# A two-layer image kernel, second convolution stage: the 5x5 and a third of the 3x3 as banded matrices on row blocks read from DRAM

## The diff under test

The expanded channels 128 to 255 (the last third of the 3x3, and the 5x5) no longer stay on the chip. TensorE expands them nine strips ahead, ScalarE copies them out, and they are stored padded to a DRAM scratch (`t23`). Blocks of 18 or 20 rows of 5 to 7 channels are read back with rows and channels on the partitions, and multiplied with banded matrices, one per horizontal tap, in float32: 20 groups per 16 rows, 11 of them with five matmuls and 9 with three, each of 256 columns. The outcome is copied, stored to a second scratch (`d23`) and read back with channels on the partitions for the gate. VectorE's taps are left for the first 128 channels, on the partitions, as even and odd rows: 16 instructions of 128x1024 per strip. Each expansion is a pair of matmuls with 64 contracted rows, even rows of the image on partitions 0 to 63 and odd ones on 64 to 127, into two banks. The projection runs as products with 64 moving columns. The split of the input, the folded 5x5 matrices and their making in `set_up` are gone; the banded matrices are loaded at the head of the stage.

```diff
+def band_groups():
+
+    at = 0
+    order = [("5", 0), ("5", 1), ("3", 0), ("3", 1), ("5", 2), ("5", 3), ("3", 2), ("3", 3), ("5", 4), ("5", 5),
+             ("5", 6), ("5", 7), ("3", 4), ("3", 5), ("5", 8), ("5", 9), ("3", 6), ("3", 7), ("both", 0), ("3", 8)]
+    for kind, n in order:
+        first, count, rows, taps = {"5": (68 + 6 * n, 6, 20, 5), "3": (7 * n, 7, 18, 3), "both": (63, 5, 20, 5)}[kind]
+        yield first, count, rows, at, taps
+        at += 2 * PATCH * count * taps
...
+def band_matrices(dw3, dw5):
+
+
+
+    out = np.zeros((P, BAND_COLUMNS), np.float32)
+    kernels = np.concatenate([np.pad(dw3[2 * C:], ((0, 0), (1, 1), (1, 1))), dw5])
+    for first, count, rows, at, taps in BAND_GROUPS:
+        edge, size = (5 - taps) // 2, 2 * PATCH * count
+        for c in range(count):
+            for dx in range(taps):
+                for dy in range(taps):
+                    for y in range(2 * PATCH):
+                        out[rows * c + y + dy, at + size * dx + 2 * PATCH * c + y] = kernels[first + c, edge + dy, edge + dx]
+    return out
...
+    put("dw3", dw3[:2 * C].reshape(2 * C, 9))
+    put("ffn_in01", np.tile(fi[:2 * C].T, (2, 1)))
+    put("ffn_in23", np.tile(fi[2 * C:].T, (2, 1)))
+    put("ffn_outT", a["L0_conv_ffn_out_w"].T)
...
+
+    def window(s, o, tap):
+        i, dx = o + tap // 3, tap % 3
+        q, j = (1, i // 2) if i % 2 == 0 else (0, i // 2)
+        return t_sb[:, s % 2, q, j:j + QR, dx + 1:dx + 1 + W]
...
+                r = QR * (s % per_image)
+                if s >= 2:
+                    sp.wait_ge(s_t, t_index["narrow", s - 2, 2] + 1)
+                for q in range(2):
+                    sp.dma_start(zx_sb[image(q), s % 2, :, :].rearrange("p r x -> p (r x)"),
+                                 src[:, q, r + 1 - q:r + 1 - q + TR, :].rearrange("c r x -> c (r x)")
+                                 ).then_inc(zx_in.sem_of(s), 16)
...
+                    sp.wait_ge(s_t, t_index["wide", s - 2, 1] + 1)
+                sp.dma_start(zy_sb[:, s % 2, :, :].rearrange("p r x -> p (r x)"),
+                             src[:, :, r:r + QR, :].rearrange("c q r x -> (q c) (r x)")).then_inc(zy_in.sem_of(s), 16)
+
+            def store_wide(s):
+                sp.wait_ge(s_tc, t_index["wide", s, 1] + 1)
+                at = 2 + SR * (s % per_image)
+                for q in range(2):
+                    sp.dma_start(padded(s // per_image)[:, at + q:at + q + SR - 1:2, :], wide_sb[:, s % 2, q, :, :]
+                                 ).then_inc(wide_out.sem_of(s), 16)
...
+
+            def load_window(n):
+                b, (first, count, rows, _, _) = n // n_groups, BAND_GROUPS[n % n_groups]
+                if n % n_groups == 0:
+                    s = min(2 * b + 2, n_strips - 1)
+                    for k_last in range(max(s - 1, 0), s + 1):
+                        sp.wait_ge(wide_out.sem_of(k_last), wide_out.count(k_last))
+                if n >= NW:
+                    sp.wait_ge(s_toe, n - NW + 1)
+                at = 2 * SR * (b % bands_per_image) + (20 - rows) // 2
+                sp.dma_start(win_sb[0:count * rows, n % NW, :],
+                             padded(b // bands_per_image)[first:first + count, at:at + rows, :]
+                             ).then_inc(win_in.sem_of(n), 16)
+
+            def store_made(p):
+                sp.wait_ge(s_made, p + 1)
+                for j in range(2):
+                    b, (first, count, _, _, _) = (2 * p + j) // n_groups, BAND_GROUPS[(2 * p + j) % n_groups]
+                    at = 2 * SR * (b % bands_per_image)
+                    sp.dma_start(d23[b // bands_per_image].rearrange("c (r x) -> c r x", x=W)[
+                                     first:first + count, at:at + 2 * SR, :],
+                                 made_sb[0:2 * SR * count, p % ND, j, :]
+                                 ).then_inc(made_out.sem_of(p), 16)
+
+            def load_other(s):
+                for p in range(10 * (s // 2) + 10 - ND, 10 * (s // 2) + 10):
+                    sp.wait_ge(made_out.sem_of(p), made_out.count(p))
+                if s >= 2:
+                    sp.wait_ge(s_h, 2 * (s - 1))
+                at = SR * W * (s % per_image)
+                sp.dma_start(other_sb[:, s % 2, :, :].rearrange("p r x -> p (r x)"),
...
-            def conv(s, m):
-                i, dx = m // n_dx, m % n_dx
...
-                out = ps_five[i][:, :].rearrange("p (r x) -> p r x", x=W)
-                for j in range(3):
-                    n = n_dx * j + dx
-                    z = lambda t: t[:, s % 2, ROWS * i + j:ROWS * i + j + ROWS, dx:dx + W]
-                    first, end = dx == 0 and j == 0, dx == n_dx - 1 and j == 2
-                    pe.matmul(out, k.conv_hi[:, n, :], z(hi_sb), start=first, stop=False)
-                    pe.matmul(out, k.conv_hi[:, n, :], z(lo_sb), start=False, stop=False)
-                    last = pe.matmul(out, k.conv_lo[:, n, :], z(hi_sb), start=False, stop=end)
-                if dx == n_dx - 1:
-                    last.then_inc(s_five, 1)
...
+                if n > 0:
+                    pe.wait_ge(s_tc, n)
+                for q in range(2):
+                    last = pe.matmul(ps_t[q][:, 0:b - a], w("ffn_in01", image(q)),
+                                     zx_sb[image(q), s % 2, :, :].rearrange("p r x -> p (r x)")[:, a:b], start=True, stop=True)
+                last.then_inc(s_t, 1)
+
+            def expand_wide(s, c):
+                n = t_index["wide", s, c]
+                pe.wait_ge(zy_in.sem_of(s), zy_in.count(s))
+                if n > 0:
+                    pe.wait_ge(s_tc, n)
+                for q in range(2):
+                    last = pe.matmul(ps_t[q][:, :].rearrange("p (r x) -> p r x", x=W), w("ffn_in23", image(q)),
+                                     zy_sb[image(q), s % 2, 2 * c:2 * c + 2, 2:2 + W], start=True, stop=True)
+                last.then_inc(s_t, 1)
+
+            def band(n):
+                _, count, rows, at, taps = BAND_GROUPS[n % n_groups]
+                p, j, size = n // 2, n % 2, 2 * SR * count
+                pe.wait_ge(win_in.sem_of(n), win_in.count(n))
+                if j == 0 and p >= 2:
+                    pe.wait_ge(s_made, p - 1)
+                for dx in range(taps):
+                    x = dx + (5 - taps) // 2
+                    last = pe.matmul(ps_toe[p % 2][0:size, W * j:W * j + W],
+                                     bands_sb[0:count * rows, at + size * dx:at + size * dx + size],
+                                     win_sb[0:count * rows, n % NW, x:x + W], start=(dx == 0), stop=(dx == taps - 1))
+                last.then_inc(s_toe, 1)
...
                 for g in range(4):
-                    for part in range(2):
-                        last = pe.matmul(ps_y[:, P * g:P * g + P],
-                                         h_sb[:, part, 4 * half + g, :, :].rearrange("p y x -> p (y x)"), w(f"ffn_outT{part}"), start=(part == 0), stop=(part == 1))
+                    for m in range(2):
+                        last = pe.matmul(ps_y[:, P * g + C * m:P * g + C * m + C],
+                                         h_sb[:, n_windows * m + 4 * half + g, :, :].rearrange("p y x -> p (y x)"),
+                                         w("ffn_outT"), start=True, stop=True)
...
+            pe.wait_ge(s_bands, 16)
+            for r in rounds:
+                for m in range(n_slots):
+                    n = n_slots * (r + TOE) + m
+                    if m in (1, 3, 5) and 0 <= r + 1 < n_strips:
+                        expand_narrow(r + 1, m // 2)
+                    if 0 <= n < n_made:
+                        band(n)
+                    if m in (6, 8) and r + AHEAD < n_strips:
+                        expand_wide(r + AHEAD, m // 2 - 3)
...
+                for q in range(2):
+                    last = act.activation(t_sb[:, s % 2, q, :, :].rearrange("p r x -> p (r x)")[:, a:b], ps_t[q][:, 0:b - a],
+                                          ACT.Copy)
+                last.then_inc(s_tc, 1)
+
+            def copy_wide(s, c):
+                act.wait_ge(s_t, t_index["wide", s, c] + 1)
+                if s >= 2:
+                    act.wait_ge(wide_out.sem_of(s - 2), wide_out.count(s - 2))
+                for q in range(2):
+                    last = act.activation(wide_sb[:, s % 2, q, 2 * c:2 * c + 2, 2:2 + W],
+                                          ps_t[q][:, :].rearrange("p (r x) -> p r x", x=W), ACT.Copy)
+                last.then_inc(s_tc, 1)
...
+                else:
+                    for j in range(2):
+                        last = act.activation(made_sb[0:sizes[j], p % ND, j, :], ps_toe[p % 2][0:sizes[j], W * j:W * j + W],
+                                              ACT.Copy)
+                last.then_inc(s_made, 1)
+
+            def gelu(s, o):
+                act.wait_ge(s_tap, n_taps_strip * (s + 1) - 1 + o)
+                gate = acc_sb[:, s % 2, o, :, :]
```

(154 more changed lines are left out.)

138 lines of the change are left out of this document (40 added, 98 removed).

## What the kernel has to compute

```python
def _mffn(x, in_w, dw3, dw5, out_w, fW):
    t = _conv1x1(x, in_w)
    x1, x2 = (t[:, :192], t[:, 192:])
    d1 = _dwconv(x1, dw3)
    x_gate, x1_2 = (d1[:, :128], d1[:, 128:])
    x2 = _dwconv(x2, dw5)
    y = jax.nn.gelu(x_gate, approximate=False) * jnp.concatenate([x1_2, x2], axis=1)
    y = _conv1x1(y, out_w)
    ...                                  # rfft2 of 8x8 patches * fW, irfft2
x = x + _mffn(_layernorm(x, ln2_w, ln2_b), ffn_in_w, dw3_w, dw5_w, ffn_out_w, fft_W)
```

## Baseline

| what | value |
|---|---|
| median of 3 runs | 11448.46 us |
| the profiled execution's own time, and its span | 11439.18 us, 11437.3 us |
| busy share of the span: PE, DVE, ACT, POOL | 94%, 82%, 49%, 32% |
| 3x3 taps on DVE (L1532) in 6000 to 6400 us | x274, 331.99 us busy |
| first and last 100 us stretch with such taps | 3500 to 3600 us (x63), 8000 to 8100 us (x15) |
| one strip: 24 taps, so 400 us x 24 / 274 | 35.0 us |
| granted TensorE clock, 6000 to 6400 us | 1.00 of full speed |

### Profiler output for the unedited kernel

The page is one execution under the profiler, slowest core; times in us unless marked ns, Lnnn a source line. Parts: engine busy times, 40 slices in busy tenths (PEclk is TensorE's granted clock), DMA queues, the critical chain, the costliest instruction groups (busy, mean ns, idle before and its releaser), DMA issues. The chain is left out here.

```text
span 11437.3 us, 167748 instructions
## 1 busy us (share of the span) xinstructions
PE 10791.4 (94%) x58362; PEld 7702.7 (67%) x58362; DVE 9362.1 (82%) x12162; ACT 5591.5 (49%) x8731; POOL 3706.9 (32%) x3204
## 2 busy tenths in 40 slices
PE   8989998999999999999999999999899899978888
PEld 3339993356666777777777777777788788844444
DVE  7761116964448999999999999999788788889999
ACT  6760005667774333333333333333455455557766
POOL 5650000368881000000000000000333466668887
PEclk9999999999999999999999999999999999999999
DMA  5553333699994333333333333333344333367777
GB/s 166 171 155 77 77 77 113 175 252 316 314 312 127 88 89 87 86 86 88 86 86 86 88 89 88 86 86 78 124 148 140 123 137 133 126 177 201 202 204 185
DMA packets 1161751, 1580.94 MB, mean 138 GB/s; under 512 B 81760, under 2 KB 935008, under 8 KB 1123936
## 3 DMA queue, kind: packets, MB, share of 16 engines
q1 hardware_dynamic: 1160928, 1570.20, 48.3%
HBM read 928.65 MB, written 507.00 MB: 126 GB/s over the span
## 5 line engine op out<-in xcount | busy, mean ns | idle before, releaser
L1532 DVE SCALAR_TENSOR_TENSOR conv_ffn()_acc<-conv_ffn()_t,all_w,conv_ffn()_acc 128x1024 f32<-128x1024 f32 x3072 | 3742.3, 1273 | 2.3 <-ACT conv_ffn()_acc L1483 2.3
L1887 POOL TENSOR_TENSOR line_attention(row,)_sq<-line_attention(row,)_ct 128x512 f32<-128x512 f32 x256 | 266.0, 1040 | 5114.4 <-ACT line_attention(row,)_ct L1827 5113.5
L1415 PE MATMUL psum<-conv_ffn()_hi,conv_hi 128*128 128x512 f32 x3840 | 1836.1, 478 | 0.0
L1476 ACT ACTIVATE conv_ffn()_t<-psum 128x434 f32<-128x434 f32 (+1 forms) x1152 | 614.0, 533 | 2278.4 <-PE psum L1401 2278.4
L1417 PE MATMUL psum<-conv_ffn()_hi,conv_lo 128*128 128x512 f32 x3840 | 1518.8, 396 | 0.0
L1416 PE MATMUL psum<-conv_ffn()_lo,conv_hi 128*128 128x512 f32 x3840 | 1516.7, 395 | 0.0
L1401 PE MATMUL psum<-conv_ffn()_zx,all_w 128*128 128x434 f32 (+1 forms) x2304 | 1026.7, 527 | 13.3 <-DMA conv_ffn()_zx<-scratch_z 12.0
L1416 PEld LDWEIGHTS psum<-conv_ffn()_lo,conv_hi 128*128 128x128 f32 x3840 | 726.2, 189 | 267.2 <-issue 150.5
L1415 PEld LDWEIGHTS psum<-conv_ffn()_hi,conv_hi 128*128 128x128 f32 x3840 | 725.3, 189 | 267.1 <-issue 150.9
L1417 PEld LDWEIGHTS psum<-conv_ffn()_hi,conv_lo 128*128 128x128 f32 x3840 | 721.3, 188 | 174.4
L693 DVE COPY gram()_qk<-psum 128x512 f32<-128x512 f32 x256 | 177.0, 692 | 722.3 <-PE psum L665 722.3
(11 more groups left out here) (322 smaller groups left out, 23619.2 us busy)
## 6 DMA issues: line engine op xcount, KB each, us to landing
conv_ffn()_zp<-scratch_z SPq DMA_DIRECT2D x128, 780.0 KB, 4.2
conv_ffn()_zx<-scratch_z SPq DMA_DIRECT2D x512, 162.5 KB, 3.6
scratch_z<-project_out()_z SPq DMA_DIRECT2D x128, 520.0 KB, 6.4
gram()_g<-scratch_glob SPq DMA_DIRECT2D x256, 258.0 KB, 3.9
project_out()_g<-scratch_glob SPq DMA_DIRECT2D x256, 258.0 KB, 6.5
project_in()_x<-x SPq DMA_DIRECT2D x64, 1024.0 KB, 6.9
project_out()_l<-scratch_gated SPq DMA_DIRECT2D x256, 256.0 KB, 7.3
project_out()_x<-x SPq DMA_DIRECT2D x256, 256.0 KB, 7.9
```

The lines of the kernel that those rows point to most:

```text
L1415: pe.matmul(out, k.conv_hi[:, n, :], z(hi_sb), start=first, stop=False)
L1476: act.activation(t_sb[:, s % 2, part, :, :].rearrange("p r x -> p (r x)")[:, a:b], ps_t[n % 2][:, 0:b - a], ACT.Copy).then_inc(s_tc, 1)
L1532: dve.scalar_tensor_tensor(acc, window(s, part, t), weight(part, t), acc, ALU.mult, ALU.add).then_inc(s_tap, 1)
```

## Forecast, written ahead of the run

TensorE was to bound the strip at 28 us, put at 30 us with the gate wait: 3840 us for 128 strips plus about 130 us filling and tail (before: 4480 and 35), 545 us less, so 10900 us, range 10560 to 11290.

## On the chip

Change in run time: -3.3%.

The changed kernel takes 11071.75 us (median of 4 runs, 11070.48 to 11080.43) against 11447.9 us before (median of the runs taken with it): ratio 0.9673, 95% interval 0.9656 to 0.969. That is 376 us less; the forecast was 545 us less.

What follows compares the result with a forecast made beforehand.

Steps and rivals of the forecast that it cites:

- VectorE stops being the limit, at most 25.3 us per strip: Second convolution stage: 16 taps instead of 24 leave VectorE at most 19.5 + 5.8 = 25.3 us of a 35.0 us strip.
- TensorE's sum of 28 us with paired expansions: TensorE per strip: banded matmuls 17.2, paired expansions 4, projection 3.4, frequencies 1.7, back 1.8 us; 31.5 us if unpaired.
- the interpolated 0.42: Price in us of a banded matmul of 256 columns, taken between float32 prices for 128 and 434 columns; 41 make 17.2 us.
- That the pairs overlap: Ten expansion matmuls, paired on separate rows of the array, should overlap: 4 us per strip against 7.4 us unpaired.
- A wait through the last result and the next gate, put at 2 us on top: The result added last waits for TensorE's last product and holds up the next gate; 28 us paired becomes 30 us per strip.
- DMA at 27 us per strip, close behind: A strip moves about 6.7 MB instead of 3.0; at 249 GB/s full load that takes 27 us, close behind TensorE.
- the danger named for the other side: Single queue, some 33 transfers per strip: round trips and issue could stretch it to 37 us, about 11840 us; slower had chance 0.09.
- 130 us for filling and tail against 35: Nine rounds of filling, the load of the bands and the tail take about 130 us, where about 35 were spent before.
- strips of 30 us: Forecast time of a strip in the second convolution stage, 3840 us for 128 strips, against 35.0 us and 4480 us before.

## Afterwards

### Why the prediction was right in side and range, and too high in its gain

The kernel became faster because the change took both engines that were full down at once: a strip of the second convolution stage went from 35.2 to 31.7 us. Neither half does it alone. With eight of 24 taps per strip all but taken from VectorE in the kernel before, and nothing else, it took 11363.5 us, 85 us less, because TensorE's old work is 34.6 us per strip. With eight more taps given back to VectorE in the changed kernel it took 11399.1 us, 49 us less than before. Together they gave 376 us.

- **VectorE stops being the limit, at most 25.3 us per strip: right.** It is busy 1519.61 of 2000 us from 5000 to 7000 us, 24.1 us of a 31.7 us strip.
- **TensorE's sum of 28 us with paired expansions: this is the step that failed, by size.** Relieved of its waits (gates two taps earlier, six transfers per strip moved to ScalarE's queue) TensorE was busy 100% at 30.5 us per strip. A banded product costs 0.45 us, not the interpolated 0.42 (41 of them: 18.4 instead of 17.2 us). The expansions cost 4.9 us, not 4: three pairs of 0.93 and two of 1.06 us. Of that miss 0.4 us was arithmetic: six products of 434 columns and four of 512, at the forecast's own prices, make 4.4 us (and 7.7 instead of 7.4 unpaired). Projection, frequencies and way back were each 0.1 to 0.2 us dearer.
- **That the pairs overlap: right.** With weights of 128 rows, which can't share the array, a pair took 1.46 instead of 0.93 us and the kernel 11201.2 us, 129 us more. A full overlap would have been 0.72 us. The Trainium skill, page TensorEngine Tiling (Array Packing), section Key Properties, says that tiles work in parallel and that a change of the tiling mode drains the engine. The parallel part agrees with the 0.93 against 1.46 us. A price of the change fits the same run: without pairs the other products of a strip cost 0.75 us less, 0.15 us per pair. That a drain is the reason is not shown.
- **A wait through the last result and the next gate, put at 2 us on top: right in kind, but it was half of the story.** On top of TensorE's 30.5 us came 1.2 us. The circle (residual, seven taps and two gates on VectorE 12.0 us, then from projection to way back on TensorE 19.1 us) makes 31.1 us, 0.6 more than TensorE's work; with the six transfers moved away all strips but one of 64 took just that. The other 0.6 us stood in no term: 20 of some 126 gates waited for their load from DRAM, 15.5 us in 2000, and after ten of TensorE's waits the granted clock fell and the strip took 32.8 to 34.5 us. Gates two taps earlier alone won 13 us, because they then waited 147.3 us for that load; the transfers moved alone won 70, both together 145.
- **DMA at 27 us per strip, close behind: about right in load, and the danger named for the other side was real, in mild form.** 211 GB/s in 31.7 us are 6.7 MB, as forecast, at a share of 0.76, 24 us. But the one queue spent 96% of its time in issuing the 32 transfers of a strip; four loads of the residual took 0.93 us each to issue at the median, and 0.64 us on the other queue. It held the strip by half a microsecond, not at 37 us (which would have made 11800 us, not 11840). The 96% is not all fixed work: the same 32 issues add up to 30.0 us per strip here and to 23.3 us in the kernel with weights of 128 rows. What stretches them stays open.
- **130 us for filling and tail against 35: about right.** The first tap comes 98 us later than before, and the last store is issued 22 us after the last tap's start instead of 18: 103 us more, where 95 were forecast.

In the ledger: strips of 30 us would have made 3840 us from the first tap to the last, measured are 4034.0, 194 more; the old stage was 4505.8 there, not 4480, which gives 26 back. With the 8 us of filling and tail that makes 176 us, and the two profiled executions lie 369 us apart instead of 545 (the medians 376). That the strip's 30 us came so near 31.7 is in part luck: TensorE's sum was 2.5 us too low, and the wait on top 0.8 us too high.

### What to carry to other kernels

When two engines are full in a stage, taking work from one buys only the distance to the other, so price both sums before and after, and take the new products from start-to-start times of the same shape or add a margin to an interpolation. Once the engines are relieved, look for circles (result, next input, result) and at the issuing queue itself, not only at the share of the DMA engines. That a queue issues all the time does not make it the limit; a run that relieves it tells. Test such a tie by relieving two at a time: here the pair was worth 145 us where the single steps gave 13 and 70.

### What was not expected of the hardware

- Less work on TensorE made the kernel slower. With eight banded products fewer per strip ahead of the projection it took 11377.5 us instead of 11071.75: TensorE waited 3.36 us, and then the granted clock was 0.55 over 7 us, mostly the 1.2 GHz level; 16 records of the projection took 3.47 us instead of 1.83 and the ten banded ones behind them 3.54 instead of 2.19. Shorter waits did it too: in the changed kernel ten of thirteen waits of 1.1 to 3.0 us between 5000 and 7000 us were followed by a lower clock (0.81 over the next 9 us, once 0.62), those of 0.77 us by none.
- The issue of a transfer took longer on a queue without rest. Two stores of the residual took 1.36 us each at the median in the changed kernel, 0.63 us on ScalarE's queue, and 0.62 us on SyncE's in the run with fewer products ahead of the projection, where that queue issued 78% of the time. Which causes which is not shown. With the transfers moved, SyncE's other 26 issues took 19.5 us per strip; with the gates early as well they took 29.1 us, although TensorE was full there. The Trainium skill, page DMA: Bandwidth & Descriptors, section Issuing engines are not separate DMA queues, says that issuing from several engines saves only the time of initiating, usually small against the transfer. Both fit: the move left the DMA share about as it was (0.78 after 0.76) and won 70 us, and a load of the residual took 0.93 us to issue against 6.0 us until it landed (medians). What counted here was the sum of the issues, 30.0 us of a 31.7 us strip.
